# Another preparation of the first chunk: factors in the copies, four rows to a partition, another order of loads

**Profile.** One profiled execution on the slowest core, in us unless ns is written; L12 is line 12 of the kernel. 1 busy time (PEld: TensorE's weight loads), 2 busy tenths in 40 slices (PEclk: granted clock), 3 DMA queues, 4 the chain that ended last, 5 costly groups with the idle time before them and its releaser, 6 DMA issues.

```text
span 1005.3 us, 16744 instructions
## 1 busy us (share of the span) xinstructions
PE 931.5 (93%) x6726; PEld 409.1 (41%) x6726; DVE 620.5 (62%) x1015; ACT 469.0 (47%) x634; POOL 232.7 (23%) x261
## 2 busy tenths in 40 slices
PE   2779999999998999988999999999999998999998
PEld 1335554544444544322544422234442222345544
DVE  6976344665877777677778867768786451252221
ACT  1324043123227332487433189873309999733240
POOL 4645076134200431000333000004300000052240
PEclk9889999999999999899999999999999999999999
DMA  8000015007000060000042000000000000000000
GB/s 258 1 0 2 1 42 63 1 2 105 1 2 2 2 105 1 1 2 2 2 80 26 21 2 2 2 2 1 1 1 22 2 2 2 1 1 1 22 1 21
DMA packets 21803, 20.26 MB, mean 20 GB/s; under 512 B 4064, under 2 KB 21472, under 8 KB 21728
## 3 DMA queue, kind: packets, MB, share of 16 engines
q1 hardware_dynamic: 18528, 16.06, 8.6%
q10 hardware_dynamic: 3200, 3.15, 1.0%
HBM read 12.78 MB, written 6.29 MB: 19 GB/s over the span
## 4 chain that ended last, share of the span: by engine, by line
PE 76%; DVE 8%; ACT 6%; issue 6%; DMA 2%; POOL 1%; SPq 1%; ACTq 0%; DVEq 0%; POOLq 0%
PE ps L1119 12%; PE ps L1090 11%; PE ps L1091 11%; PE ps L1092 11%; PE ps L1268 8%; PE ps L1223 7%; ACT inter L733 6%; PE ps L1120 6%; PE ps L1251 4%; DVE sg L1031 2%; DVE sg L1028 1%; DVE oT L819 1%; PE ps L1235 1%; PE ps L1194 1%; DMA qreg<-qk_split 1%
## 5 line engine op out<-in xcount | busy, mean ns | idle before, releaser
L733 ACT ACTIVATE inter<-ps 128x1024 f32<-128x1024 f32 (+3 forms) x320 | 265.9, 898 | 34.9 <-PE ps L1235 19.5
L639 POOL TENSOR_TENSOR inter<-wreg,inter 128x512 f16<-128x512 f32 x112 | 129.4, 1158 | 644.7 <-ACT inter L722 644.5
L1031 DVE TENSOR_REDUCE sg<-ps 128x2 f32<-128x1024 f32 (+3 forms) x217 | 220.3, 1037 | 49.2 <-PE ps L1235 24.1
L743 ACT ACTIVATE wreg<-ps,gelu_in 128x512 f32<-128x512 f32 x112 | 77.1, 689 | 270.3 <-PE ps L1092 270.2
L1119 PE MATMUL ps<-wd,inter 128*128 128x512 f16 x512 | 170.8, 380 | 0.0
L895 DVE SCALAR_TENSOR_TENSOR wreg<-ps,kappa,wreg 128x512 f32<-128x512 f32 x128 | 95.7, 748 | 107.9 <-PE ps L1092 102.0
L1028 DVE TENSOR_REDUCE sg<-ps 128x1 f32<-128x512 f32 (+3 forms) x206 | 120.8, 632 | 64.7 <-PE ps L1223 43.7
L1268 PE MATMUL ps<-inter,v 128*17 128x512 f32 (+3 forms) x1280 | 150.1, 541 | 0.7
L1120 PE MATMUL ps<-wd,inter 128*128 128x256 f16 x512 | 139.6, 273 | 0.0
L1223 PE MATMUL ps<-kreg,qreg 48*128 48x512 f16 (+3 forms) x640 | 109.5, 355 | 18.5 <-DVE sg L1031 11.6
L1251 PE MATMUL ps<-qreg,kreg 50*128 50x512 f16 (+3 forms) x640 | 110.4, 355 | 16.2 <-ACT inter L733 10.6
(11 more groups left out here) (136 smaller groups left out, 899.4 us busy)
## 6 DMA issues: line engine op xcount, KB each, us to landing
qk_split<-oT SPq DMA_DIRECT2D x4, 1024.0 KB, 4.5
kreg<-qk_split SPq DMA_DIRECT2D x24, 128.0 KB, 4.8
qreg<-qk_split SPq DMA_DIRECT2D x24, 128.0 KB, 8.5
xres<-in_L_attn_x ACTq DMA_DIRECT2D x4, 512.0 KB, 9.1
out_x<-xres SPq DMA_DIRECT2D x4, 512.0 KB, 2.9
kreg<-in_L_ffn_up_W_packed ACTq DMA_DIRECT2D x4, 256.0 KB, 5.7
kreg<-in_L_ffn_gate_W_packed SPq DMA_DIRECT2D x4, 256.0 KB, 6.9
kreg<-in_L_ffn_down_W_packed SPq DMA_DIRECT2D x1, 1024.0 KB, 9.5
```

Of the source, the lines that this page charges most:

```text
L639: pool.tensor_tensor(inter[:, 1, u, :], prod_ring[:, u % 3, :], inter[:, 0, u, :], ALU.subtract).then_inc(s_inter, 1)
L733: act.activation(p_ring[:, pair % 8, :, 0:w], ps[:, 512 * b:512 * b + 1024].rearrange("p (a q) -> p a q", a=2)[:, :, 0:w], ACT.Exp, scale= ...
L1031: dve.tensor_reduce(m_part[:, r, part, col:col + 9:8], both[:, :, 0:width], AX.X, ALU.max).then_inc(s_slot_read, 1)
```

**Starting point.**

- median of three runs: 1003.79 us (1000.8 to 1006.43)
- profiled execution: 1007.13 us, its span 1005.3 us
- TensorE busy (PE): 931.5 us, 93%
- VectorE busy (DVE): 620.5 us, 62%
- ScalarE busy (ACT): 469.0 us, 47%
- GpSimd busy (POOL): 232.7 us, 23%
- granted TensorE clock, mean: 0.983

**Reference program.**

```python
def _L0_ffn_ref(x, gate_W_packed, gate_scales, up_W_packed, up_scales, down_W_packed, down_scales):
    ...
    Wg = dequant_nvfp4(gate_W_packed, gate_scales)   # 2048 x 256: LUT[code] * scale of its block of 32
    Wu = dequant_nvfp4(up_W_packed, up_scales)       # 2048 x 256
    Wd = dequant_nvfp4(down_W_packed, down_scales)   # 256 x 2048
    gate = jnp.einsum('th,nh->tn', xt, Wg)
    up = jnp.einsum('th,nh->tn', xt, Wu)
    gelu = jnp.tanh(0.7978845608028654 * (gate + 0.044715 * gate ** 3)) * gate * 0.5 + gate * 0.5
    inter = gelu * up
    out = jnp.einsum('tn,hn->th', inter, Wd)
...
x = x + 0.5 * _L0_ffn_ref(_layernorm(x, axis=-1), ...)
x = x + _L0_attn_ref(_layernorm(x, axis=-1), L0_attn_w_project, L0_attn_w_out)
x = x + 0.5 * _L0_ffn_ref(_layernorm(x, axis=-1), ...)
```

**Modification.** The powers of two are no longer multiplied into the scales and the projection weights; they go into ScalarE's and VectorE's copies of the transposed groups. A partition holds four consecutive rows of a block of 512 in packed codes and scales. The up scales, the down scales and the first up piece are loaded by ScalarE's queue ahead of x. The first two decodes come earlier, groups 2 and 3 are transposed into banks 2 and 3, the high half of the product in the first chunk is copied by ScalarE, and the groups behind the tiles come one or so tiles later.

```diff
-        for p, n in zip(range(FIRST_PIECES, 3 * NPIECE), (0, 1, 3, 4, 6, 8, 9, 10, 11, 12)):
+        for p, n in zip(range(FIRST_PIECES, 3 * NPIECE), (1, 2, 4, 5, 7, 8, 10, 11, 12, 13)):
             behind[n] += [2 * p, 2 * p + 1]
-        behind[13] += [6 * NPIECE, 6 * NPIECE + 1]
-        behind[14] += [6 * NPIECE + 2, 6 * NPIECE + 3]
+        behind[14] += [6 * NPIECE, 6 * NPIECE + 1]
+        behind[15] += [6 * NPIECE + 2, 6 * NPIECE + 3]
...
         def load_packed(queue, m, q):
...
-            at = slice(2 * q, 2 * q + 2)
-            queue.dma_start(dst.rearrange("p (j r) -> p j r", j=NJ)[:, at, :],
-                            src.rearrange("(j p two) c -> p j (two c)", p=P, two=2)[:, at, :]).then_inc(s_packed[m][q], 16)
+            queue.dma_start(dst[:, 512 * q:512 * q + 512],
+                            src.rearrange("(q p r) c -> q p (r c)", p=P, r=TPC)[q]).then_inc(s_packed[m][q], 16)
+
+        def load_scales(queue, dst, src):
+            queue.dma_start(dst[:, :, :].rearrange("p (q r) b -> p q (r b)", r=TPC),
+                            src.rearrange("(q p r) b -> p q (r b)", p=P, r=TPC)).then_inc(s_scales, 16)
...
         def _(sp):
-            sp.dma_start(sg[:, :, :].rearrange("p (j two) b -> p j (two b)", two=2),
-                         gate_scales.rearrange("(j p two) b -> p j (two b)", p=P, two=2)).then_inc(s_scales, 16)
-            sp.dma_start(su[:, :, :].rearrange("p (j two) b -> p j (two b)", two=2),
-                         up_scales.rearrange("(j p two) b -> p j (two b)", p=P, two=2)).then_inc(s_scales, 16)
-            sp.dma_start(sd[:, :, :], down_scales.rearrange("(k p) b -> p k b", p=P)).then_inc(s_scales, 16)
+            load_scales(sp, sg, gate_scales)
             for q in range(NPIECE):
                 load_packed(sp, 0, q)
...
-            normalise(pool, own, 0, 0)
-
-
-            pool.wait_ge(s_scaled, 1)
+            pool.wait_ge(s_scales, 48)
...
             for n in range(6):
                 decoded(n)
+                if n == 0:
+                    normalise(pool, own, 0, 0)
...
         def w_bank(k):
-            return bank(4 + k % W_BANKS)
+            return bank(k) if k in (2, 3) else bank(4 + k % W_BANKS)
...
+        MATRIX = ("gate", "up", "down", "proj", "out")
+
+        def factor(k):
+            m = MATRIX.index(groups[k][0])
+            return mul_w[:, m:m + 1]
...
         def _(act):
+            load_scales(act, su, up_scales)
+            act.dma_start(sd[:, :, :], down_scales.rearrange("(k p) b -> p k b", p=P)).then_inc(s_scales, 16)
+            load_packed(act, 1, 0)
             for k in range(NCH):
                 if k == 1:
-                    for q in range(NPIECE):
+                    for q in range(1, NPIECE):
                         load_packed(act, 1, q)
...
                 act.wait_ge(s_wt, k + 1)
-                act.activation(high, src, ACT.Copy).then_inc(s_wh, 1)
+                act.wait_ge(s_scaled, 1 if groups[k][0] in MATRIX[:3] else 2)
+                act.activation(high, src, ACT.Copy, scale=factor(k)).then_inc(s_wh, 1)
...
-            def ffn_chunk(cc, job, first=False):
+            def first_chunk():
                 for n in range(NT):
-                    act.wait_ge(s_gate, cc * NT + (n + 1))
-
-                    act.wait_ge(s_prod, cc * NT + (1 if n < 3 else n - 1))
+                    act.wait_ge(s_gate, n + 1)
+                    act.wait_ge(s_prod, 1 if n < 3 else n - 1)
                     act.activation(gelu_ring[:, n % 3, :], bank(n % 2), ACT.Gelu_apprx_tanh,
                                    scale=gelu_in[:, 0:1]).then_inc(s_gelu, 1)
-                    for k in behind[n] if first else ():
+                    if n:
+                        high(0, n - 1)
+                    for k in behind[n]:
                         weights_high(k)
-                if job is not None:
-                    x_high(job)
+                high(0, NT - 1)
+                x_high(1)
...
                 dve.wait_ge(s_wh, k + 1)
-                dve.tensor_tensor(low, src, high, ALU.subtract).then_inc(s_wl, 1)
+                dve.scalar_tensor_tensor(out=low, in0=src, scalar=factor(k), in1=high, op0=ALU.mult,
+                                         op1=ALU.subtract).then_inc(s_wl, 1)
...
+            decode(0)
             dve.wait_ge(s_const, 1)
             amax_on_diagonal(1, 3)
...
             aggregate()
+            decode(1)
             powers(1, slice(0, 3), W_POW + FP4_POW)
-            for k, s in enumerate((sg, su, sd)):
-                last = dve.tensor_scalar(s[:, :, :], s[:, :, :], mul_w[:, k:k + 1], None, ALU.mult)
-            last.then_inc(s_scaled, 1)
-            decode(0)
+            dve.sem_inc(s_scaled, 1)
...
             last.then_inc(s_yn, 1)
-            decode(1)
...
                 powers(2, slice(3, 5), P_POW)
-                dve.tensor_scalar(proj_nat, proj_nat, mul_w[:, 3:4], None, ALU.mult)
-                dve.tensor_scalar(out_nat, out_nat, mul_w[:, 4:5], None, ALU.mult)
...
                     product(0, n)
-                    dve.wait_ge(s_prod, n + 2)
-                    dve.tensor_copy(inter[:, 0, n, :], prod_ring[:, n % 3, :]).then_inc(s_ihigh, 1)
...
             x_low(0)
+            weights_low(2)
             decode(3)
-            weights_low(2)
             weights_low(3)
...
-                    pe.wait_ge(s_scaled, 2)
-                if k >= W_BANKS:
+                    pe.wait_ge(s_proj_in, 16)
+                    pe.wait_ge(s_out_in, 16)
+                if k >= 4:
                     pe.wait_ge(s_wl, k - W_BANKS + 1)
...
-                    pe.wait_ge(s_wl, groups.index(("up", n // 2)) + 1)
+                    pe.wait_ge(s_wl, groups.index(("up", n // 2)) + 1 + (n == 1))
...
-                pe.wait_ge(s_wl, len(groups))
+                pe.wait_ge(s_wl, 6 * NPIECE)
                 for m in range(TPC):
                     for part in range(4):
                         down(0, m, part)
...
             first_chunk()
             pe.wait_ge(s_xl, 2)
+            pe.wait_ge(s_wl, len(groups))
```

More of the change, by code:

```diff
@@ L692, in x_high, with high @@
                 act.activation(xT[buf][:, 0, :, :], XT_BANKS, ACT.Copy).then_inc(s_xh, 1)
-            def ffn_chunk(cc, job, first=False):
+            def first_chunk():
                 for n in range(NT):
-                    act.wait_ge(s_gate, cc * NT + (n + 1))
-                    act.wait_ge(s_prod, cc * NT + (1 if n < 3 else n - 1))
+                    act.wait_ge(s_gate, n + 1)
+                    act.wait_ge(s_prod, 1 if n < 3 else n - 1)
                     act.activation(gelu_ring[:, n % 3, :], bank(n % 2), ACT.Gelu_apprx_tanh,
                                    scale=gelu_in[:, 0:1]).then_inc(s_gelu, 1)
-                    for k in behind[n] if first else ():
+                    if n:
+                        high(0, n - 1)
+                    for k in behind[n]:
                         weights_high(k)
-                if job is not None:
-                    x_high(job)
+                high(0, NT - 1)
+                x_high(1)
+            def high(cc, n, projected=0):
+                k = cc * NT + n
+                act.wait_ge(s_prod, k + 2)
+                if n == 0:
+                    act.wait_ge(s_down_done, 1 + TPC * cc)
+                if n == NT - 2 and projected:
+                    act.wait_ge(s_slot, projected)
+                act.activation(inter[:, 0, n, :], prod_ring[:, n % 3, :], ACT.Copy).then_inc(s_ihigh, 1)
             weights_high(0)
@@ L710, in _ @@
             weights_high(3)
-            ffn_chunk(0, 1, first=True)
+            first_chunk()
             pair, slot, qk = 0, 0, 0
[L714 to L722, removed]
             for (kind, n, u, at), had in zip(order, before):
@@ L745, in _ @@
                     if u:
-                        high(n, u - 1, had)
+                        high(n, u - 1, had["projected"])
                 elif kind == "up" and u == NT - 1:
-                    high(n, u, had)
+                    high(n, u, had["projected"])
                 elif kind == "transpose":
@@ L927, in first_chunk @@
                         amax_on_diagonal(2, 2)
-                    if n == AMAX_TILE + 3:
+                    if n == AMAX_TILE + 5:
                         projections_powers()
@@ L1067, in transpose_weights @@
                             v = vals[n % 4].rearrange("p (r k j) -> p r k j", r=2, k=2)
-                            src, at = v[:, a, kt, P * (j % 2):P * (j % 2) + P], D * kt + P * a
+                            src, at = v[:, a, kt, j % 2::2], D * kt + P * a
                         elif kind == "proj":
@@ L1134, in first_chunk @@
                         amax_rows(2, slice(3, 5))
-                    if n == AMAX_TILE + 2:
+                    if n == AMAX_TILE + 4:
                         amax_everywhere(2, 2)
                 transpose_x(1)
-                pe.wait_ge(s_wl, len(groups))
```

(1 more changed line is left out.)

**Predicted.** TensorE bounds the kernel except in the first 78 us. An earlier first gate product and less VectorE work, not fully adding up, start the down products at 93 to 94 instead of 102.4 us: likeliest 995 us, range 989 to 1000.

**Outcome.** The kernel now needs 1.3% less time.

The changed kernel takes 990.35 us (990.04 to 992.37, four runs) against 1004.54 us (1000.80 to 1006.43): a ratio of 0.9868 with a 95% interval of 0.9835 to 0.9900, 14.2 us faster. The profiled execution took 992.37 us, its span 990.6 us.

The account below looks back on a forecast made before the run.

Parts of the forecast that it names:

- the start of the gate products: Ahead of the first gate product, read at 40.03 us: 8 to 11 us back, so that it starts near 30 us.
- GpSimd's work from 26.33 us: Ahead of the first gate product: GpSimd multiplies the first pieces during statistics and normalising, not as late as 26.33 to 29.7 us.
- the order that was to bring it: Ahead of the first gate product: first decode and GpSimd multiplication not waiting for the maxima, separate transpose banks; 8 to 11 us.
- The length behind it: From 30 us to the down products: 62 to 65 us of products and transposes, VectorE work about as long; start at 93 to 94 us.
- the copies and the scaling of the projections: Behind the first gate product VectorE loses sixteen copies, 7.7 us, and projection scaling, 1.0 us; some 5 us leave the bound stretch.
- VectorE as the limit behind the first gate product: From 30 us to the down products: VectorE work about as long as TensorE's 62 to 65 us; some 5 us leave it.
- ScalarE's room for the copies: Up to the first down product: ScalarE takes the copies easily, being busy 31 of 102 us.
- the 903 us behind the down products: Behind the first down product, read at 102.40 us: the remaining 900 us should move as one piece.
- The strongest way to the other side: First chunk: ScalarE's high half a tile later delays GpSimd and VectorE, x lands later, early start lost: 1006 us; slower 0.04.

**Why the prediction was right in its number and wrong in its place.**

**The number.** Forecast was a fall of some 9 us to 995 us, in a range of 989 to 1000 us. Measured were 990.35 us against 1004.54 us, a fall of 14.2 us: the right side and inside the range, 1.6 times the forecast gain.

**The step that failed: the start of the gate products.** The prediction took a row of the chain of waits, a gate product at 40.03 us, as the first one, and expected it near 30 us. The chain lists only the work on the path that ended last; TensorE's own list has the first gate product at 27.00 us before and at 24.13 us after. The gain there is 2.9 us, not 10. Nor was GpSimd's work from 26.33 us that on the first pieces, as the prediction read it: in the kernel before they were multiplied from 15.25 and 19.38 us. And the order that was to bring it brings nothing: with the order of loads, the early decodes and the place of the normalising undone alone, the changed kernel took 990.61 us instead of 990.35 us, and its first gate product came at 23.14 us. What the early decodes give, x takes back by landing behind more loads (VectorE waits 3.45 us for it, until 11.79 us). The 2.9 us come with what that kernel still has of the change. Its trace shows three places: the scales are there at 6.64 us instead of 8.71 us in the kernel before, VectorE's three multiplications of the scales (0.3 us each) are gone, and the low half of the first up group stands ahead of a decode of 1.3 us instead of behind it. None of these, nor the two further banks, was run alone.

**The length behind it.** The prediction put 62 to 65 us from the first gate to the first down product. That was measured: 63.0 us. But it held this for about what it had been, having read the start 13 us too late; before, it was 74.6 us. So the forecast had some 7 us too much gain ahead of the first gate product and almost 12 us too little behind it. That the time fell into the range is in part luck: the two errors have opposite signs.

**The main cause.** Of the 14.5 us that the traces differ by up to the first down product, 11.6 us are gained behind the first gate product, because VectorE, whose low halves TensorE waits for, no longer falls so far behind there: it is rid of the copies and the multiplications of the projection weights, and TensorE no longer stops at tile 4 for the projection maxima. In that stretch VectorE's work falls from 60.0 to 52.5 us, TensorE's gaps from 11.4 to 5.3 us, and the granted clock rises from 0.88 to 0.97, which goes with 5.5 us less for the same 300 TensorE instructions. Undone one at a time in the changed kernel, the parts cost: the copies of the high half back on VectorE 10.6 us (1000.93 us); the small product of the projection maxima back behind tile 4 7.6 us (997.93 us); the old list of groups behind the tiles 3.9 us (994.28 us); the two multiplications of the projection weights back on VectorE 3.0 us (993.39 us). The runs of the last two overlap with those of the changed kernel. In the traces the down products come 8.6, 8.0, 3.9 and 3.7 us later. Either sum, 25 or 24 us, is far over 14.2 us, so they are not shares: they hang together.

**Why a copy costs more than itself.** The prediction counted some 5 us for the copies and the scaling of the projections together in the bound stretch and held that part of it would be lost. Done alone in the kernel before, the move of the copies brought 5.0 us (999.82 us), and the product of the maxima two tiles later 3.9 us (1000.91 us). Put back into the kernel after, the copies cost 10.6 us by the medians and 8.6 us by the start of the down products. Two things come with them. TensorE's gaps ahead of transposes that wait for VectorE's low halves grow, from 3.55 to 4.49 us at the first such place and from 0.98 to 3.86 us at a later one, and the products behind a gap run at a granted clock of 0.50, the lower of the two levels (1.2 of 2.4 GHz), one every 0.43 us instead of every 0.22 us. And VectorE's other instructions last longer: its work rises by 10.4 us, of which the copies are 7.2 us. Some of the rest is seen in single rows: two tiny operations on the powers took 1.05 and 0.98 us instead of 0.17 us each, while GpSimd multiplied a piece. With the product of the maxima put back VectorE's work rose by 5.4 us, though nothing was added to it, and the same two operations took 1.06 and 0.98 us beside GpSimd again. So a shift in time changes what runs beside what; how much of the cost is due to this, and how much to the gaps and the clock, no run separates.

In the kernel before, the wait of each engine for the other is plain at tile 4: VectorE full and TensorE busy 3.55 of 9 us, then TensorE full at a clock of 0.56 and VectorE busy 1.27 of 6 us. There the idle time of each is made by the other's delay a few us earlier. The Trainium skill, "TensorE: Matmul & The Clock Gate", section "What's actually happening", says that the throttled clock is the default and that activity releases it; the traces agree, with 0.56 after the sparse stretch before and 1.00 for tile 5 of the kernel after, which follows on a busy one.

**What was passed over.** The diff moves the small product that spreads the projection maxima from behind tile 4 to behind tile 6. The prediction did not speak of it, though the waits of TensorE before show 4.2 us for it. It was worth 3.9 us alone, and 7.6 us when undone in the changed kernel.

**What was right.** VectorE as the limit behind the first gate product, ScalarE's room for the copies (its work in the stretch rises from 24.5 to 34.8 us, and VectorE's waits for it there are 2.3 us in all), and the 903 us behind the down products, which moved as one piece (903.55 and 903.32 us). The strongest way to the other side, a high half that comes too late from ScalarE, did not happen in the changed kernel: GpSimd waits for those halves, 19.4 us in all in the first 100 us, but between the first gate and the first down product VectorE never waits for GpSimd, and TensorE's waits for GpSimd's multiplications are 0.4 us in the first 100 us.

**What stays open.** From the side of the kernel before, the copies and the maxima together bring 8.2 us (997.24 us), and the new list on top of them nothing (999.16 us): there the multiplications of the projection weights fall between the decodes, take 1.97 and 1.27 us, and are followed by a gap of 4.12 us on TensorE, which by its row waits for GpSimd. That the list needs the multiplications gone fits both sides, but it is not shown: the kernel before with all three parts and without the multiplications was not run. Nor were the two further banks and the loads of four rows taken alone.

**What to carry to other kernels.**

Read the first instruction of a kind from its engine's own list, never from the chain that ended last: the chain leaves out what was not on it. Where two engines feed each other with little slack, don't sum what one loses: look for the gap it opens on TensorE, the clock behind the gap, the wait that comes back, and the instructions that now fall beside another engine's and last longer; taking work off the engine that falls behind can be worth more than the work. And a tiny instruction placed where it must wait for the other engine's queue (here a product of 2 columns) can cost as much as a row of large ones.

**What the runs showed of the hardware.**

A decode's two shifts of 128x512 int32 took 0.75 us in one place of the kernel before and 2.57 us in another. GpSimd was multiplying a piece beside both. At the second place its two multiplications had begun first and took 2.25 us; at the first place they took 3.37 us. So it is once VectorE and once GpSimd that lasts longer:

```profile
27.37 0.75 DVE L819 TENSOR_SCALAR oT<-kreg 128x512 int32<-128x512 int32 x2
26.33 3.37 POOL L586 TENSOR_TENSOR v<-oT,su 128x512 f32<-128x512 f16 x2 [1.59 <-DVE oT L825]
34.22 2.57 DVE L819 TENSOR_SCALAR oT<-kreg 128x512 int32<-128x512 int32 x2
32.95 2.25 POOL L586 TENSOR_TENSOR v<-oT,su 128x512 f32<-128x512 f16 x2 [1.03 <-DVE oT L825]
```

The Trainium skill, "GPSIMD Engine Reference", section "8. Key points", says that GpSimd shares its SBUF interfaces with VectorE and contends with some of its instructions. The trace agrees in these rows; how much of a given delay is due to it no run here isolates. The size of the instruction does not protect it: an operation on two columns, 0.17 us in the changed kernel, took 1.05 us in the kernel with the copies put back, where GpSimd's multiplications ran from 63.96 to 66.03 us. So VectorE's load in this stretch hangs on what GpSimd does beside it, which is one more reason why one move of an instruction changes the durations of others.

The low half with a factor took 0.74 us instead of 0.68 us for 128x512, 28 times: some 1.7 us more on VectorE, the one cost of the change that the runs show on that engine.
